# Experts of layers 0 and 2: gathered tokens held in TensorE, weights of four experts streamed beside each other

**Profile.** The page is one execution under the profiler, slowest core; times in us unless marked ns, Lnnn a source line. Parts: engine busy times, 40 slices in busy tenths (PEclk is TensorE's granted clock), DMA queues, the critical chain, the costliest instruction groups (busy, mean ns, idle before and its releaser), DMA issues. The chain is left out here.

```text
span 3182.9 us, 66757 instructions
## 1 busy us (share of the span) xinstructions
PE 2882.6 (91%) x27158; PEld 2426.1 (76%) x27158; DVE 1842.5 (58%) x3245; ACT 1340.0 (42%) x2197; POOL 408.3 (13%) x575
## 2 busy tenths in 40 slices
PE   7999789995979995779996789999999999999968
PEld 6999647773947775647774758999999999999857
DVE  5665478865268873568882424555555555555433
ACT  4555347770137772237772203344334434434311
POOL 3444300001000000000000022020110202000000
PEclk9999879997979996879997859999999999999869
DMA  5889697733687741577751623010101010000026
GB/s 170 329 305 344 256 239 187 185 95 112 238 191 182 187 116 30 203 180 190 179 136 48 214 70 82 1 41 1 41 1 41 1 41 1 1 1 1 18 75 218
DMA packets 193698, 394.02 MB, mean 124 GB/s; under 512 B 30480, under 2 KB 161937, under 8 KB 182638
## 3 DMA queue, kind: packets, MB, share of 16 engines
q1 hardware_dynamic: 179853, 344.12, 37.0%
q10 hardware_dynamic: 13540, 45.60, 3.7%
HBM read 290.13 MB, written 99.52 MB: 122 GB/s over the span
## 5 line engine op out<-in xcount | busy, mean ns | idle before, releaser
L878 DVE TENSOR_REDUCE L_xattn_tops<-psum 128x1 f32<-128x896 f32 x672 | 704.6, 1084 | 176.5 <-PE psum L704 174.8
L801 ACT ACTIVATE L_xattn_probs<-psum 128x512 f32<-128x512 f32 x1176 | 612.5, 601 | 343.9 <-PE psum L717 341.6
L1877 DVE TENSOR_SCALAR_CACHE_REDUCE L_units_raw<-psum 128x448 f32<-128x448 f32 x448 | 277.4, 619 | 461.2 <-PE psum L1793 458.7
L1837 ACT ACTIVATE L_units_raw<-L_units_raw,L_units_negmax 128x896 f32<-128x896 f32 x224 | 221.7, 1037 | 592.4 <-DVE L_units_negmax L1887 592.4
L1813 PE MATMUL psum<-wide_tokens,L_units_high 128*128 128x386 f32 x1568 | 456.9, 358 | 1.4 <-DVE L_units_low L1896 1.4
L704 PE MATMUL psum<-L_xattn_keys,L_xattn_q_stack 96*128 96x448 bf16 (+1 forms) x1344 | 389.1, 373 | 58.4 <-DMA L_xattn_q_stack<-query_parts 22.9
L717 PEld LDWEIGHTS psum<-L_xattn_q_stack,L_xattn_keys 99*128 99x128 bf16 (+1 forms) x4704 | 308.0, 98 | 169.7 <-issue 76.6
L717 PE MATMUL psum<-L_xattn_q_stack,L_xattn_keys 99*128 99x128 bf16 (+1 forms) x4704 | 405.8, 222 | 6.3 <-POOL L_xattn_q_stack L850 2.2
L1814 PE MATMUL psum<-wide_tokens,L_units_low 128*128 128x194 f32 x1568 | 395.5, 252 | 0.0
L733 PE MATMUL psum<-L_xattn_probs,L_xattn_values 128*17 128x128 f32 x9408 | 330.8, 276 | 2.2 <-issue 2.0
L1813 PEld LDWEIGHTS psum<-wide_tokens,L_units_high 128*128 128x128 f32 x1568 | 294.8, 188 | 11.2 <-DVE L_units_low L1896 1.6
(11 more groups left out here) (449 smaller groups left out, 3985.7 us busy)
## 6 DMA issues: line engine op xcount, KB each, us to landing
key_parts<-proj_parts SPq DMA_DIRECT2D x84, 672.0 KB, 4.4
L_xattn_keys<-key_parts SPq DMA_DIRECT2D x252, 224.0 KB, 4.4
L_xattn_keys<-key_parts SPq DMA_DIRECT2D x252, 168.0 KB, 3.6
L_ffn_w<-in_L_ffn_W SPq DMA_DIRECT2D x32, 1024.0 KB, 5.6
values_scratch<-held ACTq DMA_DIRECT2D x12, 1904.0 KB, 10.1
L_xattn_values<-values_scratch SPq DMA_DIRECT2D x45, 476.0 KB, 6.9
values_scratch<-proj_values ACTq DMA_DIRECT2D x9, 1904.0 KB, 9.1
L_ffn_w<-in_L_ffn_w SPq DMA_DIRECT2D x16, 1024.0 KB, 7.2
```

The source lines that it names most:

```text
L801: act.activation(group_probs(k), score_bank(k), ACT.Exp).then_inc(sem("probs"), 1)
L878: dve.tensor_reduce(tops[:, h % 2, 2 * c + w:2 * c + w + 1], top_slot(n), AX.XY, ALU.max)\
L1837: act.activation(half, half, ACT.Exp, bias=new).then_inc(sem("probs"), 1)
L1877: dve.tensor_scalar(raw[u % 2][:, s * SUB:s * SUB + width], bank(g, s % 2, 0, width), 0.0, None, ALU.add, ALU.max, accum_out=tops[:, h, s: ...
```

**Old kernel.**

- time, median of 3 (lowest to highest): 3182.09 us (3175.96 to 3183.64)
- profiled execution: its time, its span: 3184.66 us, 3182.9 us
- busy PE, PEld, DVE, ACT, POOL: 91%, 76%, 58%, 42%, 13%
- layer 0: attention: 727.7 to 774.4 us
- layer 0: experts, first instruction to end of the last addition: 775.6 to 879.2 us
- of that: probabilities ready; selection: 781.5 us; 789.8 to 793.5 us
- layer 2: attention: 1703.7 to 1740.4 us
- layer 2: experts, the same: 1741.4 to 1820.2 us
- of that: probabilities ready; selection: 1747.7 us; 1755.2 to 1757.4 us

**Computes.**

```python
x = x + _L0_ffn_ref(_layernorm(x, axis=-1), gate_w, w_gate, w_up, w_down)
# probs = softmax over the experts; per expert e: the 32 (layer 0) or 16 (layer 2)
# tokens of largest probability, and that probability as weight.
# layer 0: out[tok] += weight * (silu(x[tok] @ w_gate[e]) * (x[tok] @ w_up[e])) @ w_down[e]
# layer 2: out[tok] += weight * (gelu(x[tok] @ W1[e] + b1[e]) @ W2[e] + b2[e])
```

**Patch.** A new stage, `gathered_experts`, takes the place of the self attention's entry and of `expert_ffn` for layers 0 and 2. Router, biases and the first 14 (layer 0) or 10 (layer 2) weight transfers of 1 MB are issued on the SyncE queue in the attention, behind the attention's own. Each expert has 32 slots. From the selection a cumulative count gives each picked token its slot; a matmul with the 0/1 matrix `slots` gathers the tokens as columns (`xgT`). TensorE then holds an expert's 32 tokens, 128x32, and streams the expert's weights, 512 columns at a time; four experts write to four strips of 32 rows of one PSUM bank. ScalarE and VectorE work on four experts at a time, 4 units instead of 16. The activations are transposed back (`turn`), the product back holds 32 columns of them and streams the second weights, and one matmul per four experts with the weighted `scatter` matrix spreads the slots over the tokens. In layer 0 the second weights of experts 4 to 7 are loaded into buffers of the first products.

```diff
@@ -2285,6 +2285,7 @@
             for i in range(2):
                 sp.dma_start(rope[:, i, :], a["rope"][i]).then_inc(sem("rope"), 16)
             sp.dma_start(wo[:], a[n + "wo"].rearrange("(k p) n -> p k n", p=128)).then_inc(sem("late"), 16)
+            g.load_ahead(sp)
 
         @block.tensor
         def _(pe):
@@ -2961,6 +2963,332 @@
+def gathered_experts(layer, attention, ahead, router, w1, w2, picks, w_up=None, router_bias=None, b1=None, b2=None,
+                     gelu=False):
+
+    n = f"L{layer}_ffn_"
+    SL = 32
+    G = 128 // SL
+    ALL_W2 = w_up is None
+    FIRST_W = [(name, e) for e in range(G) for name in ((w1, w_up) if w_up else (w1,))]
+    LAST_W = [(name, e) for e in range(G, E) for name in ((w1, w_up) if w_up else (w1,))]
+    LOADS = FIRST_W + [(w2, e) for e in range(G)] + LAST_W + [(w2, e) for e in range(G, E)]
+    SMALL = 16 * (1 + (router_bias is not None) + 2 * (b1 is not None))
+    W1_LANDED = 32 if w_up else 16
+
+    def stage(nc, g, a):
+        with ExitStack() as outer:
+            wst = Stage(nc, outer, f"L{layer}_experts")
+            router_w, bias = wst.sb("router", [128, DG, E]), wst.sb("bias", [T, E])
+            if b1:
+                b1_rows, b2_rows = wst.sb("b1_rows", [E, FF]), wst.sb("b2_rows", [E, D])
+            w1_buf = wst.sb("w1", [128, E, DG * FF])
+            up_buf = wst.sb("up", [128, E, DG * FF]) if w_up else None
+            w2_buf = wst.sb("w2", [128, E if ALL_W2 else G, FG * D])
+
+            def w2_of(e):
+                return w2_buf[:, e, :] if ALL_W2 or e < G else w1_buf[:, e - G, :]
+
+            def load_weights(sp, name, e):
+                if name == w2:
+                    src = dram(a[n + name], e * (D * FF), [[D, 128], [128 * D, FG], [1, D]])
+                    sp.dma_start(w2_of(e).rearrange("p (j d) -> p j d", j=FG), src).then_inc(wst.sem(f"w2_{e}"), 16)
+                else:
+                    buf = w1_buf if name == w1 else up_buf
+                    src = dram(a[n + name], e * (D * FF), [[FF, 128], [128 * FF, DG], [1, FF]])
+                    sp.dma_start(buf[:, e, :].rearrange("p (k f) -> p k f", k=DG), src).then_inc(wst.sem(f"w1_{e}"), 16)
+
+            def load_ahead(sp):
+                sp.dma_start(router_w[:], a[n + router].rearrange("(k p) e -> p k e", p=128))\
+                  .then_inc(wst.sem("small"), 16)
+                if router_bias:
+                    sp.dma_start(bias[:], row_view(a[n + router_bias], 0, E)).then_inc(wst.sem("small"), 16)
+                if b1:
+                    sp.dma_start(b1_rows[:], a[n + b1]).then_inc(wst.sem("small"), 16)
+                    sp.dma_start(b2_rows[:], a[n + b2]).then_inc(wst.sem("small"), 16)
+                for name, e in LOADS[:ahead]:
+                    load_weights(sp, name, e)
+
+            g.load_ahead = load_ahead
+            attention(nc, g, a)
+            experts(nc, g, wst, router_w, bias, b1_rows if b1 else None, b2_rows if b1 else None, w1_buf, up_buf, w2_of,
+                    load_weights)
...
+            xgT = st.sb("xgT", [128, DG, E * SL])
...
+            HALF = FF // 2
+
+            def gate_bank(group, half):
+                return bank(g, half if w_up else 2 * group + half)
+
+            def up_bank(half):
+                return bank(g, 2 + half)
+
+            @block.sync
+            def _(sp):
+                for name, e in LOADS[ahead:]:
+                    if name == w2 and e >= G and not ALL_W2:
+                        sp.wait_ge(sem("inner_in_psum"), 2)
+                    load_weights(sp, name, e)
...
+                pe.wait_ge(sem("picked"), 1)
+                pe.transpose(bank(g, 3, 0, E), picked[:], g.ident[0:E, 0:E]).then_inc(sem("pickedT_in_psum"), 1)
+                pe.wait_ge(sem("weightsT"), 1)
+                pe.transpose(bank(g, 2, 0, E), weightsT[:], g.ident[0:E, 0:E]).then_inc(sem("weights_in_psum"), 1)
+                pe.wait_ge(sem("pickedT"), 1)
+                pe.matmul(bank(g, 1, 0, E), upto[:], pickedT[:], start=True, stop=True).then_inc(sem("rank_in_psum"), 1)
+                pe.wait_ge(sem("slots"), 1)
+                for k in range(DG):
+                    last = pe.matmul(bank(g, 5, k * E * SL, (k + 1) * E * SL), g.xn[:, k * 128:k * 128 + 128],
+                                     slots[:].rearrange("t e s -> t (e s)"), start=True, stop=True, skip_group_check=True)
+                last.then_inc(sem("xgT_in_psum"), 1)
+                pe.wait_ge(sem("half_weights"), 1)
+                pe.wait_ge(sem("xgT"), 1)
+
+                def inner_products(group, half):
+                    mine = range(group * G, group * G + G)
+                    for e in mine:
+                        pe.wait_ge(landed(f"w1_{e}"), W1_LANDED)
+                    if w_up:
+                        at_least(pe, sem("act"), 2 * (group - 1) + half + 1)
+                    first = True
+                    if b1:
+                        pe.wait_ge(sem("owner"), 1)
+                        pe.matmul(gate_bank(group, half), owner[:, group * G:group * G + G, :].rearrange("o e s -> o (e s)"),
+                                  b1_rows[:, half * HALF:half * HALF + HALF], start=True, stop=False,
+                                  skip_group_check=True)
+                        first = False
+                    for out, buf in ((gate_bank(group, half), w1_buf), (up_bank(half), up_buf))[:2 if w_up else 1]:
+                        for k in range(DG):
+                            for e in mine:
+                                rows = slice(e % G * SL, e % G * SL + SL)
+                                col = k * FF + half * HALF
+                                last = pe.matmul(out[rows, :], xgT[:, k, e * SL:e * SL + SL],
+                                                 buf[:, e, col:col + HALF], start=(first and k == 0),
+                                                 stop=(k == DG - 1), skip_group_check=True)
+                    last.then_inc(sem("inner_in_psum"), 1)
+
+                def turn(group, half):
+                    u = 2 * group + half
+                    pe.wait_ge(sem("act"), u + 1)
+                    at_least(pe, sem("actT"), u)
+                    for j in range(FG // 2):
+                        col = half * HALF + j * 128
+                        last = pe.transpose(bank(g, 7, j * 128, j * 128 + 128), act_out[:, group, col:col + 128], g.ident)
+                    last.then_inc(sem("turned"), 1)
+
+                def back(group):
+                    mine = range(group * G, group * G + G)
+                    for e in mine:
+                        pe.wait_ge(landed(f"w2_{e}"), 16)
+                    pe.wait_ge(sem("actT"), 2 * group + 2)
+                    for j in range(FG):
+                        for e in mine:
+                            rows = slice(e % G * SL, e % G * SL + SL)
+                            last = pe.matmul(bank(g, 4 + group, 0, D)[rows, :], actT[:, group, j, rows],
+                                             w2_of(e)[:, j * D:j * D + D], start=(j == 0), stop=(j == FG - 1),
+                                             skip_group_check=True)
+                    last.then_inc(sem("back"), 1)
+
+                def spread(group):
+                    pe.wait_ge(sem("y"), group + 1)
+                    pe.matmul(bank(g, 6, 0, D), scatterT[:, group, :], y[group][:], start=(group == 0 and not b2),
+                              stop=(group == 1)).then_inc(sem("spread"), 1)
+
+                inner_products(0, 0)
+                inner_products(0, 1)
+                pe.wait_ge(sem("scatter"), 1)
+                for group in range(2):
+                    last = pe.transpose(bank(g, 4, group * T, group * T + T),
+                                        scatter[:, group * G:group * G + G, :].rearrange("t e s -> t (e s)"), g.ident)
+                last.then_inc(sem("scatterT_in_psum"), 1)
+                turn(0, 0)
+                inner_products(1, 0)
+                turn(0, 1)
+                inner_products(1, 1)
+                pe.wait_ge(sem("scatterT"), 1)
+                back(0)
+                if b2:
+                    pe.matmul(bank(g, 6, 0, D), weightsT[:], b2_rows[:], start=True, stop=False)
+                turn(1, 0)
+                turn(1, 1)
+                spread(0)
+                back(1)
+                spread(1)
...
+                def square(group, half):
+                    act.wait_ge(sem("inner_in_psum"), 2 * group + half + 1)
+                    act.activation(part(cube, group, half), gate_bank(group, half), ACT.Square)\
+                       .then_inc(sem("square"), 1)
+
+                def bend(group, half):
+                    if w_up:
+                        act.wait_ge(sem("inner_in_psum"), 2 * group + half + 1)
+                        act.activation(part(tanh, group, half), gate_bank(group, half), ACT.Tanh, scale=0.5)\
+                           .then_inc(sem("tanh"), 1)
+                    else:
```

(177 more changed lines are left out.)

**Forecast.** TensorE was taken to set the pace in both expert stages. Gains of 51 us in layer 0 and 31 us in layer 2, taken as 80 us in all, gave 3102 us, range 3084 to 3130.

**Outcome.** The kernel now needs 2.4% less time.

The changed kernel took 3104.51 us (median of 4, 3095.18 to 3114.45) beside 3182.47 us (median of 4, 3175.96 to 3183.64): ratio 0.976, 95% interval 0.9726 to 0.9793, 78 us less. The profiled execution took 3106.3 us, its span is 3104.6 us.

The account below looks back on a forecast made before the run.

Parts of the forecast that it names:

- The rate of the strips: Layer 0 experts: four strips at the cross attention's rate take 26 us for 97.8 us; an inner unit 4.3 us.
- slow first unit: Layer 0 experts: 3.5 us added for a first unit at the slower pace.
- Routing on the path: Expert stages: routing moves ahead of the products; layer 0's gathered tokens stand at about 790 us.
- The weights in time: Layer 0: early 14 loads take 36 us at 407 GB/s inside the attention; last four land by 814 us, before use.
- The sum: Both expert stages: 51 us gained in layer 0, 31 us in layer 2, taken as 80 us in all.
- case for slower: Expert stages: strips of 512 columns follow each other, routing adds some 10 us per stage; 3200 us, chance 0.04.

**Why the prediction was right.**

**The main cause.** Four strips of TensorE's array stream the weights of four experts at the same time. With a wait behind each expert, so that the strips follow each other, and all else kept (early weights, gather, a quarter as many units on ScalarE and VectorE), the kernel took 3214 us, 32 us more than before the change, in place of 3104.5 us; the waits themselves are some 12 us of that, by estimate. In layer 0 the products' busy time fell from 97.8 us to 26.1 us, and with the wait it was 91.9 us. So neither the gather, nor early weights, nor fewer units give the gain without the strips. What the strips would give with 16 units was not run.

**The rate of the strips.** The prediction took it from the cross attention of the same kernel, where strips of 17 rows took 1.07 us for 32 records of 128 columns, and so had 26 us for layer 0's products plus 3.5 us for a slow first unit, 29.5 us. Measured: 26.1 us with the slow unit. An inner unit took 3.43 us, not 4.3 us. The Trainium skill, "TensorE: Matmul & The Clock Gate", Part 3, "Measured speedup vs the span model", has three strips of 32 columns at 2.38 times one; this trace agrees and goes further: 32 records in 3.43 us are 8 steps of 0.43 us, four abreast. One strip's four records, kept alone by the wait, took 1.96 us, in which sixteen ran when nothing held them apart (1.72 us).

**Routing on the path.** Predicted: the gathered tokens at about 790 us, where the products had run beside the routing before. They were there at 789.65 us. TensorE's granted clock was 0.50, the 1.2 GHz level, in the 15 us of routing, and the first unit took 5.9 us for 3.43 us, some 2.4 us more; 3.5 us were allowed. That is no price of the routing alone: the clock had fallen in the attention, where TensorE stood idle from 765 to 770 us, and in the kernel before it was 0.50 from 770 to 775 us too and 0.56 in the experts' first 12 us.

**The weights in time.** Predicted: 14 early transfers fit into the attention at 407 GB/s, the last four land before use. The attention was not slowed, at 350 GB/s. The last four came 1.87 us late, and this part failed: they were issued at 799 us, earlier than the 802 us forecast, but moved at 258 GB/s and landed at 815 us, not by 814 us, and the faster strips wanted them sooner. The product that waited then began at a granted clock of 0.50 and took 5.00 us for 3.64 us, so that the lateness cost some 3 us. With no early loads the kernel took 3145.65 us: they carry 41 of the 78 us, and only together with the strips, for in the kernel before early loads alone gave nothing in the whole (3183.87 us beside 3183.39 us). This is a chain of two limits: before the change TensorE paced the stage, and once the strips had made it nearly four times as fast, the transfers would have paced it; with no early loads layer 0's products waited 9.3 and 23.4 us for weights.

**The sum.** Predicted: 51 us in layer 0, 31 us in layer 2, taken as 80 us; measured 78 us. The total was nearer than its parts, and that was luck. The stages gave 56.3 and 33.6 us, 8 us more than forecast (3.4 us of it in layer 0's products, 26.1 us for 29.5 us), and a term was missing: the cross attention of layer 3, whose code did not change, took 7.9 us more, because its first loads landed 26.1 us after its start in place of 18.6 us. Two profiles of the kernel before show 18.6 and 19.3 us, six kernels with changes in the expert stages 24.8 to 27.2 us, also the one whose layer 2 is as before. What in those programs slows these loads was not found. The rest of the program took 3.7 us more. The last stage took 91.5 us in the changed kernel's profile and 87.8 us before; the five other kernels with changed expert stages have 84.4 to 88.1 us there, so that is not laid to the change.

**The other side.** The prediction's case for slower, strips that follow each other with routing ahead of them, was put at 3200 us. Brought about by a wait behind each expert, it took 3214 us, some 12 us of which are the waits.

**What to carry to other kernels.**

A matmul whose held operand has 32 columns leaves three quarters of the streaming to be had (here 97.8 us of busy TensorE became 26.1 us): give four independent products their own strips of 32 output rows, take the strips in turn, and look in the trace for records that share their busy time. Before counting the gain, work out what paces the stage next; here the nearly four times faster TensorE needed 14.7 MB of weights moved into an attention whose DMA engines stood at 0.14. And compare the stages that did not change as well: 8 of 90 us went back in one of them.

**What the runs showed of the hardware.**

The order of issue mattered less than expected. When one expert's records were issued in a row in place of the strips in turn, a unit with four records in a row on each strip took 3.43 us as before; a product back, with 16 in a row, took 11.48 us for 3.64 us. The Trainium skill, "TensorE: Matmul & The Clock Gate", Part 3, "The mechanism", says that matmuls start and end strictly in program order. Taken so, four in a row on each of four strips would need 13 steps for 16 records, 5.6 us, not the half of 3.43 us that was measured; the measurement decides. The same run shows where the overlap ends. In its first product back in layer 0 the first strip's records start 0.216 us apart; as the thirteenth of them starts, at 812.04 us, the next strip's first one starts beside it, and so it is at each later change. So the last four records of a strip run beside the next strip's first four, and with more than that still to start the next strip was held up. Three changes save 12 of 64 steps, and 52 steps of 0.216 us are 11.2 us, close to the 11.48 us measured.

Unchanged transfers of an unchanged stage had landed after 18.6 and 19.3 us in two profiles of one program, and after 24.8 to 27.2 us in those of six others, at 269 GB/s and 219 GB/s where the rate was read. These programs differ in other stages alone, and in one of the six the stage right ahead is as it was. That was not expected, and its cause is not known.
